# Input weights of a Mamba-2 and MLP kernel loaded by columns instead of by rows, the decay rates' exponential later, and the first blocks' steps in another order

## The edit

`in_proj` is loaded by columns, 512 to 1287 first and then 0 to 511, where it was loaded by its two halves of rows; `wi_split` waits for the first load and `wi_z` for the second. ScalarE's `rates` (table load and exponential of `a_log`) stands behind `wi_split`, `wi_z` and `xn_split:1`, VectorE's behind `wo_split`. Further steps of `FIRST` are re-ordered on all engines, of which the diff shows the start of ScalarE's and VectorE's and parts of the rest. `ORDER` and `LAST` stay.

```diff
 FIRST, act:
-        rates:0 wi_split:0 wi_z:0 dq:0 wo_split:0 xn_split:1 dq:1 dl:0 dq:2 dq:3 dl:1 dq:4 dl:2 taps:3 dl:3 dq:5
-        dt_bias:1 gate:3 gate:4 taps:4 dl:4 taps:5 gate:5 silu:3 silu:4 dq:6 dq:7 dq:8 silu:5 decay_sums:4
-        decay_matrix:4 exps:1 dl:5 decay_sums:5 decay_matrix:5 decay_sums:6 decay_matrix:6 decay_sums:7
+        wi_split:0 wi_z:0 xn_split:1 rates:0 dq:0 wo_split:0 dq:1 dq:2 dl:0 dq:3 dl:1 dq:4 dq:5 dl:2 taps:3 dq:6
+        dl:3 gate:3 gate:4 dl:4 dt_bias:1 taps:4 dq:7 dq:8 dq:9 dl:5 taps:5 gate:5 silu:3 silu:4 silu:5
+        decay_sums:4 decay_matrix:4 exps:1 decay_sums:5 decay_matrix:5 decay_sums:6 decay_matrix:6 decay_sums:7
...
 FIRST, dve:
-        stats1:1 xn:1 rates:0 wi_split:0 wo_split:0 dq:0 scale:0 wo_lo:0 dq:1 dl:0 stats1:0> scale:1 xn:0> dq:2
-        xn_split:1 scale:2 dl:1 dq:3 dq:4 scale:3 scale:4 dt_bias:1 conv:3 softplus:1 conv:4 decays:1 conv:5
-        sums:1 dq:5 dl:4 scale:5 dq:6 dq:7 dq:8 dl:5 scale:6 gb_copy:1 dl:3 xdt:2 yoff:2 decayed_products:2
+        stats1:1 xn:1 wi_split:0 wo_split:0 rates:0 dq:0 wo_lo:0 dq:1 scale:0 stats1:0> scale:1 xn:0> dq:2
+        xn_split:1 scale:2 dl:1 dq:3 dq:4 scale:3 scale:4 dt_bias:1 dq:5 conv:3 dl:4 scale:5 softplus:1 conv:4
+        decays:1 conv:5 sums:1 dq:6 dl:5 dq:7 dq:8 dq:9 dl:3 gb_copy:1 scale:6 decayed_products:2 xdt:2 yoff:2
...
@@ -468,8 +467,9 @@
             load_x(0, 1)
-            for k in range(KD):
-                sp.dma_start(wi_raw[:, k, :], in_proj[P * k:P * k + P, :]).then_inc(wi_loaded[k], 16)
+            rows = in_proj.rearrange("(k p) n -> p k n", p=P)
+            sp.dma_start(wi_raw[:, :, DI:], rows[:, :, DI:]).then_inc(wi_loaded[0], 16)
+            sp.dma_start(wi_raw[:, :, 0:DI], rows[:, :, 0:DI]).then_inc(wi_loaded[1], 16)
@@ -583,12 +583,12 @@
             def wi_split(i, par, _):
-                for k in range(KD):
-                    act.wait_ge(wi_loaded[k], 16)
+                act.wait_ge(wi_loaded[0], 16)
                 act.activation(wi[:, 0, :, XBC:], wi_raw[:, :, DI:DI + CONV], ACT.Copy).then_inc(wi_hi, 1)
                 act.activation(wi[:, 0, :, DI:XBC], wi_raw[:, :, DI + CONV:], ACT.Copy).then_inc(wi_hi, 1)
 
             def wi_z(i, par, _):
+                act.wait_ge(wi_loaded[1], 16)
                 act.activation(wi[:, 0, :, 0:DI], wi_raw[:, :, 0:DI], ACT.Copy).then_inc(wi_hi, 1)
```

More of the change, by code:

```diff
@@ L106 @@
         xtr:3 out:2 yo:3 yd:3 st:3 yt:3 out:3 z:0> z:1> ip:0> ip:1> x1t:1 ip:2> z:2> cs:0> gu:0 ct:0> seg:0>
[L107 to L110, removed]
@@ L111 @@
-        dn:13 st:3> out:3> z:0>> z:1>> dn:14 ip:0>> ip:1>> dn:15 x1t:1> ip:2>> z:2>>""",
-    "act": """
-        rates:0 wi_split:0 wi_z:0 dq:0 wo_split:0 xn_split:1 dq:1 dl:0 dq:2 dq:3 dl:1 dq:4 dl:2 taps:3 dl:3 dq:5
-        dt_bias:1 gate:3 gate:4 taps:4 dl:4 taps:5 gate:5 silu:3 silu:4 dq:6 dq:7 dq:8 silu:5 decay_sums:4
-        decay_matrix:4 exps:1 dl:5 decay_sums:5 decay_matrix:5 decay_sums:6 decay_matrix:6 decay_sums:7
-        decay_matrix:7 dl:6 gb_copy:1 dq:9 dq:10 xn_split:0> square:2 yt_split:2 dl:7 dq:11 dl:8 yt_split:3
-        square:3 dl:9 dl:10 dl:11 gate:0> gate:1> taps:0> dt_bias:0> x1_split:1 taps:1> taps:2> gate:2> gelu:0
+        seg:1> seg:2> gu:1 gb:0> xtr:0> gu:2 dn:0 gu:3 yo:0> seg:3> yd:0> st:0> dn:1 dn:2 yt:0> xtr:1> gu:4 gu:5
@@ new lines @@
+        dn:3 yo:1> out:0> yd:1> xt:1> gu:6 dn:4 st:1> yt:1> gu:7 dn:5 gu:8 dn:6 ip:3> out:1> z:3> z:4> gu:9
+        gu:10 ip:4> dn:7 dn:8 ip:5> z:5> cs:1> ct:1> seg:4> seg:5> gu:11 seg:6> seg:7> dn:9 dn:10 gb:1> yo:2>
+        xtr:2> gu:12 gu:13 xt:0>> yd:2> st:2> dn:11 yt:2> gu:14 xtr:3> out:2> yo:3> dn:12 yd:3> gu:15 yt:3>
+        dn:13 st:3> x1t:0> out:3> z:0>> z:1>> ip:0>> ip:1>> x1t:1> dn:14 dn:15 ip:2>> z:2>>""",
+    "act": """
+        wi_split:0 wi_z:0 xn_split:1 rates:0 dq:0 wo_split:0 dq:1 dq:2 dl:0 dq:3 dl:1 dq:4 dq:5 dl:2 taps:3 dq:6
+        dl:3 gate:3 gate:4 dl:4 dt_bias:1 taps:4 dq:7 dq:8 dq:9 dl:5 taps:5 gate:5 silu:3 silu:4 silu:5
+        decay_sums:4 decay_matrix:4 exps:1 decay_sums:5 decay_matrix:5 decay_sums:6 decay_matrix:6 decay_sums:7
+        decay_matrix:7 dl:6 gb_copy:1 xn_split:0> square:2 dq:10 yt_split:2 dq:11 dl:7 dl:8 dl:9 yt_split:3
+        square:3 dl:10 dl:11 gate:0> gate:1> taps:0> dt_bias:0> x1_split:1 taps:1> taps:2> gate:2> gelu:0
@@ L120 @@
         gelu:3 square:0> split:3 yt_split:0> gelu:4 split:4 gelu:5 split:5 xn_split:1> gelu:6 yt_split:1>
[L121 to L124, removed]
@@ L125 @@
-        split:14 x1_split:0> yt_split:3> split:15 square:3> dt_bias:0>> gate:0>> taps:0>> gate:1>> x1_split:1>
-        taps:1>> taps:2>>""",
-    "dve": """
-        stats1:1 xn:1 rates:0 wi_split:0 wo_split:0 dq:0 scale:0 wo_lo:0 dq:1 dl:0 stats1:0> scale:1 xn:0> dq:2
-        xn_split:1 scale:2 dl:1 dq:3 dq:4 scale:3 scale:4 dt_bias:1 conv:3 softplus:1 conv:4 decays:1 conv:5
-        sums:1 dq:5 dl:4 scale:5 dq:6 dq:7 dq:8 dl:5 scale:6 gb_copy:1 dl:3 xdt:2 yoff:2 decayed_products:2
[L131 to L134, removed]
-        stats1:1> xdt:1> yt_split:0> xn:1> inter:4 decayed_products:1> inter:5 yoff:1> stats2:0> ydiag:1> ln2:0>
[L136 to L141, removed]
@@ new lines @@
+        square:1> split:6 gelu:7 split:7 gelu:8 split:8 taps:3> gelu:9 gate:3> gate:4> dt_bias:1> taps:4>
+        gelu:10 silu:3> split:9 taps:5> split:10 silu:4> gate:5> silu:5> decay_sums:4> decay_matrix:4>
+        decay_sums:5> exps:1> decay_matrix:5> decay_sums:6> decay_matrix:6> decay_sums:7> decay_matrix:7>
+        gelu:11 gelu:12 split:11 gb_copy:1> split:12 xn_split:0>> gelu:13 square:2> yt_split:2> split:13 gelu:14
+        gelu:15 split:14 yt_split:3> x1_split:0> split:15 square:3> gate:0>> gate:1>> taps:0>> dt_bias:0>>
@@ new lines @@
+        x1_split:1> taps:1>> taps:2>>""",
+    "dve": """
+        stats1:1 xn:1 wi_split:0 wo_split:0 rates:0 dq:0 wo_lo:0 dq:1 scale:0 stats1:0> scale:1 xn:0> dq:2
+        xn_split:1 scale:2 dl:1 dq:3 dq:4 scale:3 scale:4 dt_bias:1 dq:5 conv:3 dl:4 scale:5 softplus:1 conv:4
+        decays:1 conv:5 sums:1 dq:6 dl:5 dq:7 dq:8 dq:9 dl:3 gb_copy:1 scale:6 decayed_products:2 xdt:2 yoff:2
+        dl:2 decayed_products:3 ydiag:2 state:2 xn_split:0> scale:7 dq:10 xdt:3 yt_split:2 dl:0 dq:11 scale:8
+        scale:9 yoff:3 stats2:2 ydiag:3 ln2:2 dl:7 yt_split:3 scale:10 state:3 stats2:3 scale:11 dt_bias:0>
+        ln2:3 dl:6 x1n:2 x1n:3 conv:0> softplus:0> x1_split:1 conv:1> decays:0> conv:2> sums:0> dl:10 inter:0
+        dl:8 dl:11 dl:9 gb_copy:0> inter:1 decayed_products:0> inter:2 xdt:0> yoff:0> ydiag:0> state:0> inter:3
+        stats1:1> xdt:1> yt_split:0> xn:1> inter:4 decayed_products:1> inter:5 yoff:1> stats2:0> ydiag:1> ln2:0>
+        yt_split:1> inter:6 state:1> xn_split:1> inter:7 inter:8 stats2:1> dt_bias:1> ln2:1> inter:9 conv:3>
+        softplus:1> conv:4> inter:10 decays:1> conv:5> sums:1> stats1:0>> gb_copy:1> decayed_products:2> xn:0>>
+        decayed_products:3> inter:11 xdt:2> inter:12 yoff:2> xn_split:0>> ydiag:2> state:2> inter:13 x1n:0>
+        x1n:1> yt_split:2> inter:14 xdt:3> yoff:3> stats2:2> ydiag:3> ln2:2> yt_split:3> state:3> inter:15
+        x1n:2> stats2:3> dt_bias:0>> ln2:3> x1_split:0> x1n:3> conv:0>> fin:0 x1_split:1> softplus:0>> ln4:0""",
@@ L142 @@
     "pool": """
         stats1:1 wi_split:0 stats1:0> xdt:2 yoff:2 xdt:3 yoff:3 stats2:2 ln2:2 stats2:3 ln2:3 split:0 split:1
-        xdt:0> split:2 yoff:0> split:3 stats1:1> xdt:1> split:4 yoff:1> split:5 stats2:0> ln2:0> split:6 split:7
-        split:8 stats2:1> stats1:0>> split:9 split:10 xdt:2> yoff:2> split:11 split:12 ln2:1> split:13 xdt:3>
-        yoff:3> stats2:2> ln2:2> split:14 stats2:3> ln2:3> split:15 fin:0""",
+        xdt:0> split:2 yoff:0> split:3 stats1:1> xdt:1> split:4 yoff:1> split:5 stats2:0> split:6 split:7
@@ L147 @@
+        split:8 ln2:0> stats2:1> stats1:0>> split:9 split:10 xdt:2> yoff:2> split:11 split:12 ln2:1> split:13
+        xdt:3> yoff:3> stats2:2> ln2:2> split:14 stats2:3> ln2:3> split:15 fin:0""",
 }
```

## The computation

```python
x = x + layernorm(mamba2(layernorm(x)))
x = x + layernorm(ffn(layernorm(x)))

def mamba2(u):                       # d_inner 512, 8 heads of 64, state 128, conv of 4 taps
    z, xBC, dt = split(u @ in_proj)  # in_proj: 256 x 1288, columns z 0:512, x B C 512:1280, dt 1280:1288
    x, B, C = split(silu(causal_conv1d(xBC, conv_w) + conv_b))
    dt = softplus(dt + dt_bias)
    A = -exp(A_log)                  # 8 numbers, the decay rates
    Y = chunked_scan(x * dt, exp(cumulative sums of dt * A), B, C) + x * D
    y = Y * silu(z)
    return (y * rsqrt(mean(y * y) + eps) * norm_w) @ out_proj        # out_proj: 512 x 256

def ffn(x):                          # three weights of 2048 x 256, 4-bit codes times scales
    return (gelu_tanh(x @ Wg.T) * (x @ Wu.T)) @ Wd.T
```

## Where the time went without the edit

| | before |
|---|---|
| median of 3 runs | 1010.66 us |
| the profiled execution | 1011.39 us, span 1009.7 us |
| PE busy | 922.0 us (91%) |
| PE weight load busy | 808.8 us (80%) |
| DVE busy | 791.9 us (78%) |
| ACT busy | 594.4 us (59%) |
| POOL busy | 338.1 us (33%) |

### Its profile

The page is one execution under the profiler, slowest core; times in us unless marked ns, Lnnn a source line. Parts: engine busy times, 40 slices in busy tenths (PEclk is TensorE's granted clock), DMA queues, the critical chain, the costliest instruction groups (busy, mean ns, idle before and its releaser), DMA issues.

```text
span 1009.7 us, 17011 instructions
## 1 busy us (share of the span) xinstructions
PE 922.0 (91%) x6048; PEld 808.8 (80%) x6048; DVE 791.9 (78%) x2079; ACT 594.4 (59%) x1010; POOL 338.1 (33%) x346
## 2 busy tenths in 40 slices
PE   0547797999999999999999999999999999999987
PEld 0436696888888888888888888888888898888887
DVE  4988776898878978798879978798879888887132
ACT  4774957574737666574737665574738565672222
POOL 2022242334242424334252424334152524233232
PEclk9967898999999999999999999999999999999999
DMA  7300000000000000000000000000000000000000
GB/s 230 115 1 11 1 12 1 12 11 2 11 1 32 1 11 1 12 22 1 12 1 32 2 11 1 12 22 1 12 1 32 1 12 1 1 22 1 1 22 11
DMA packets 13828, 17.64 MB, mean 17 GB/s; under 512 B 1712, under 2 KB 10416, under 8 KB 13744
## 3 DMA queue, kind: packets, MB, share of 16 engines
q1 hardware_dynamic: 12880, 16.53, 5.1%
q10 hardware_dynamic: 864, 0.03, 0.1%
HBM read 12.36 MB, written 4.19 MB: 16 GB/s over the span
## 4 chain that ended last, share of the span: by engine, by line
PE 75%; DVE 12%; ACT 6%; issue 4%; DMA 1%; POOL 1%; ACTq 0%; POOLq 0%; DVEq 0%
PE fb L1077 29%; PE mb L1077 15%; PE db L1077 15%; DVE xc L886 6%; PE mb L1187 5%; PE mb L1178 3%; PE mb L1196 3%; PE mb L1170 2%; PE mb L1202 1%; ACT lmat L635 1%; ACT L702 1%; DMA dsk<-in_d_skip 1%; PE mb L1134 1%; DVE raw L877 1%; PE mb L1160 1%
## 5 line engine op out<-in xcount | busy, mean ns | idle before, releaser
L573 POOL TENSOR_TENSOR hl<-hid,hl 128x512 fp32r<-128x512 f32 (+1 forms) x144 | 169.6, 1179 | 412.7 <-ACT hl L709 412.6
L1077 PE MATMUL fb<-x1t,wg 128*128 128x512 f32 (+1 forms) x864 | 215.5, 385 | 5.4 <-DVE x1t L988 5.4
L1077 PE MATMUL db<-wd,hl 128*128 128x256 f32 x1536 | 217.4, 290 | 2.5 <-POOL hl L573 2.5
L1077 PEld LDWEIGHTS db<-wd,hl 128*128 128x128 f32 x1536 | 197.9, 189 | 18.0 <-issue 10.7
L1077 PE MATMUL fb<-x1t,wu 128*128 128x512 f32 (+1 forms) x864 | 206.7, 375 | 3.4 <-ACT hid L702 3.4
L1077 PEld LDWEIGHTS fb<-x1t,wu 128*128 128x128 f32 x864 | 154.0, 193 | 37.0 <-ACT hid L702 5.2
L1077 PEld LDWEIGHTS fb<-x1t,wg 128*128 128x128 f32 x864 | 146.1, 192 | 30.3 <-DVE x1t L988 6.6
L994 DVE TENSOR_TENSOR hid<-fb,hid 128x512 f32<-128x512 f32 (+1 forms) x144 | 90.2, 627 | 75.5 <-PE fb L1077 67.5
L709 ACT ACTIVATE hl<-hid 128x512 fp32r<-128x512 f32 (+1 forms) x144 | 83.4, 580 | 105.3 <-DVE hid L994 78.9
L886 DVE SCALAR_TENSOR_TENSOR xc<-raw,cw,xc 128x256 f32<-128x256 f32 x288 | 132.8, 529 | 10.8 <-ACT xc L655 9.7
L702 ACT ACTIVATE hid<-fb 128x512 f32<-128x512 f32 (+1 forms) x144 | 78.2, 548 | 86.5 <-PE fb L1077 82.7
(11 more groups left out here) (149 smaller groups left out, 1411.7 us busy)
## 6 DMA issues: line engine op xcount, KB each, us to landing
xin<-in_u SPq DMA_DIRECT2D x16, 256.0 KB, 2.8
out<-xb SPq DMA_DIRECT2D x16, 256.0 KB, 2.2
wi_raw<-in_in_proj SPq DMA_DIRECT2D x2, 644.0 KB, 6.3
wg_raw<-in_packed SPq DMA_DIRECT2D x4, 256.0 KB, 12.2
wg_raw<-in_scales SPq DMA_DIRECT2D x4, 256.0 KB
wu_raw<-in_packed SPq DMA_DIRECT2D x4, 256.0 KB, 12.0
wu_raw<-in_scales SPq DMA_DIRECT2D x4, 256.0 KB
wd_raw<-in_packed SPq DMA_DIRECT2D x4, 256.0 KB, 11.8
```

What stands on the lines that cost most here:

```text
L573: pool.tensor_tensor(hl[:, hs, n % 2, 1, :], hid[:, hs, n % 2, :], hl[:, hs, n % 2, 0, :].bitcast(F32), ALU.subtract).then_inc(s["lo"], 1)
L1077: last = pe.matmul(ps, lhs(a, k), rhs(b, k), start=start and n == 0, stop=stop and n == len(todo) - 1, skip_group_check=check)
```

## Measured

Change in run time: -0.41%.

The kernel after the change takes 1006.63 us (median of 5 runs, 1005.66 to 1007.14) against 1010.66 us for the kernel before in the same session: 4.0 us less, a ratio of 0.9959 with a 95% interval of 0.9945 to 0.9972, that is 0.4% less (0.28% to 0.55%). The time lies inside the predicted range, 0.8 us above the predicted 1005.8 us. The profiled execution took 1006.96 us with a span of 1005.2 us, 4.5 us less than the span before.

A forecast was written before the change was run, and what follows sets the result against it. The prediction took ScalarE's wait for the small loads, holding back VectorE, to bound the start. 1010.7 - 5.0 (earlier scaling) + 0.5 (waits) = 1006.2 us, with a lean to gain 1005.8 us; range 1002.0 to 1009.0 us.

The forecast's parts named there:

- The cause: Start of ScalarE: waiting for the last small load until 12.88 us leaves some 5 us idle, holding back VectorE and the first projection.
- The next limit: VectorE's scaling of the output weights: needs small loads (12.9 us) and output weights (13.5 us), so comes 5.0 us earlier.
- the 0.5 us allowed: Behind the scaling: words and scales of the first pieces arrive just in time, with 0.5 us of waits for them.
- The low-part subtraction that left the way to the first projection: `dl:0`, about 1 us, leaves the way to the first projection but has to be done later.
- the lead is handed on to the loop: After the start: VectorE is busy 43.91 of 50 us from 60 to 110 us, PE follows, and the loop's order is unchanged.
- The other re-orderings: Rest of the changed order: up to 2 us either way, with a slight lean to a gain, 1006.2 to 1005.8 us.
- The way to the other side: Ahead of the first MLP block: an extra table load and shifted weight pieces open a wait, 1013 us; slower by over 0.2%, 0.08.

## Looking back

### Why the prediction was right, and where its terms were off

The prediction was 1005.8 us (1002.0 to 1009.0) with a chance of 0.80 for faster; measured were 1006.63 us against 1010.66.

**The cause was the named one.** It said that ScalarE stands at the head of its list for the last small load, holding back the input weights that have long landed, and that moving the decay rates' exponential behind them frees the start. That is the main cause: with this move alone the kernel took 1008.15 us against 1011.11 (ratio 0.9967), about 3.0 of the 4.0 us, and with all else of the change but this move undone it took 1009.27 us (ratio 0.9985), so that the move on top of the rest is worth about 2.6 us.

**The next limit was the right one, a little early.** It said that the scaling of the output weights would come 5.0 us earlier, at 13.5 us, bounded by their landing. VectorE did wait for that landing, 3.29 us, but until 12.65 us, so the step came 5.87 us earlier. Landings move between executions: the last small load took from 8.0 to 9.7 us from its issue in the profiles of these kernels. Behind it, the wait for the first piece's words, which ScalarE unpacks for VectorE, costs VectorE 1.01 us at 14.89 us and lowers the lead to 4.7 us (19.57 minus 14.89), more than the 0.5 us allowed. The low-part subtraction that left the way to the first projection (`dl:0`, 1.1 us) brings it back, and the first projection comes 5.75 us earlier, where about 5 were forecast.

**Two things at the start were not seen.** In the kernel before VectorE's subtraction of only 16 columns took 2.31 us (16.28 to 18.59 us) while GpSimd's subtraction ran from 15.60 to 18.57 us. In each of the five traces where the two meet it takes 2.31 or 2.32 us, and 0.17 us in the three where VectorE's comes first: VectorE stands until GpSimd's operation is over. In the profile of the kernel after this is avoided, because the z columns land later and GpSimd starts at 9.70 us, after VectorE's 9.20 us. The margin is thin: in the profile of the kernel with the two TensorE steps `dn:0` and `dn:14` put back, loaded by columns as well, GpSimd started first, at 8.87 against 9.14 us, and the subtraction took 2.31 us again. It cost nothing there, as the output weights landed only after it, at 11.8 us. The Trainium skill, "SBUF — State Buffer", section "Who interferes with whom", says that a VectorE instruction with two SBUF inputs contends with a GpSimd instruction that reads SBUF, and that the ports which the two share are "an exclusive lock"; the traces agree, with 2.31 against 0.17 us. Second, with `in_proj` loaded by rows and the exponential moved, the ScalarE step waits for two loads, and its table load of 1.28 us started only at 8.87 us, when a load had landed; with one load to wait for it ran at 3.75 us, in idle time. The Trainium skill, "Perfetto Trace Analysis", section "Identifying Dependency Chains", says that an instruction waiting on several engines may get separate wait instructions put in front of it. Here the two waits are for two DMA loads; that one of them stands ahead of the table load would fit the trace, and no run here shows it.

**What the loads by columns are worth depends on the order behind them.** Loads by columns start the split of the weights 4.0 us earlier when only the exponential is moved, and that kernel goes from 1008.15 to 1006.64 us, a likely 1.5 us whose intervals overlap. With the new order loads by rows give 1007.38 us and the same ratio, 0.9959, as loads by columns, since VectorE's wait for the output weights takes up the difference.

**The step that missed: "the lead is handed on to the loop".** The lead of 5.75 us at the first projection is 6.65 us at 115 us, but 5.2 us at 126 us and 4.2 to 4.4 us from 204 us on. The larger part, 1.5 us, goes between the scan's product of B and C (`gb:0>`) and its first output product (`yo`), which are 7.24 us apart instead of 5.76 us. The new order sets the MLP's first down product (`dn:0`) from ahead of `gb:0>` to between the two, behind the MLP's third tile. Two things are seen there. TensorE works 3.94 of the 8 us ahead of `gb:0>` instead of 4.82 and is granted 0.69 of its clock over the next 7.3 us, at the lower of its two levels (1.2 GHz) until about 113 us and at 2.4 GHz from then on; the matmuls at the lower clock make about 1.2 of the 1.5 us. And ScalarE's third `split`, which `yo` waits for by way of the decay matrix, has to wait for `dn:0` to leave its buffer, which makes the other 0.3 us; both are estimates from the one trace. The kernel before, with the old place, had 1.00 of its clock in the same stretch, 5.8 us long:

```profile
107.20:115.20 8.00, 4.82 (x33) 4.21 (x33) 7.30 (x15) 7.49 (x17) 1.12 (x1) 0.79 0.00 0
115.20:121.00 5.80, 4.46 (x35) 4.08 (x35) 3.51 (x6) 4.76 (x12) 2.14 (x2) 1.00 0.00 0
```

With only `dn:0` put back into its old place, the profile kept its lead at 6.25 us and ended 6.1 us ahead. All three profiled kernels with the new place lose 1.3 to 1.5 us there, the four others with the old place none. That the place of `dn:0` is what keeps the clock down isn't shown, though: the clock fell ahead of either place (at about 102.8 and 103.9 us), and with `dn:0` put back it had returned before 107.4 us, ahead of `dn:0` at 107.43 us. So where in the work the fall comes, which differs between executions (1.2 and 0.4 us ahead of the MLP's second tile in these two, with the same steps up to there), stays an untested rival. What the step is worth in the median is not settled either: 1005.99 us with runs from 1004.34 to 1007.92, too near 1006.63. The remaining 0.8 to 1.0 us are lost up to 204 us. Filling the layernorm's wait with `dn:14` again didn't give them back (1007.01 us; the wait reappeared as 0.74 us ahead of the next MLP product), and their cause stays open.

**The other re-orderings** were counted as up to 2 us either way with a lean to a gain. In the profiles they are ahead when the MLP starts (6.8 us of lead at its first matmul, 4.7 us in the kernel with the old order but the moved exponential and the column loads) and behind by 204 us (4.2 against 4.7 us). The first of these isn't sure: two kernels with the new order and the same steps up to there had 6.4 and 4.3 us of lead at that matmul. On the whole they bring nothing that can be measured: 1006.64 us and a ratio of 0.9955 without them, 1006.63 us and 0.9959 with them, in two sessions.

**The way to the other side** was one table load more on ScalarE that opens a wait. The kernel after has three table loads of ScalarE more than the one before (140 against 137; one of them comes with the moved exponential, as the kernel with that move alone has 138), and the first cumulative sum has a lead of only 4.9 us, 0.8 us under that of the first projection; 13 us later, at the first `gb`, the lead is 6.3 us, so no wait of that kind reached the end.

**The sum.** Its 5.0 us for the earlier scaling measured 5.9, its 0.5 us of waits for pieces 1.2 (1.0 us of waiting, and VectorE's small step for the decay rates, which now stands there), and `dl:0` out of the way gave the 1.1 us that it had only mentioned: 5.75 us at the first projection. The loss on the way to the loop, 1.3 us from there to the end, had no term, and left 4.4 us in the profile and 4.0 us in the median, where 4.9 were forecast. That the total came within 0.8 us owes something to luck: the start gave more than it was forecast to, a loss that nobody had foreseen took more than that back, and the last 0.4 us of the forecast were a lean without a row behind it.

### What to carry to other kernels

An in-order engine makes everything behind a step wait for that step's data. Put a step whose data come late and are needed late (here 8 numbers whose load was counted with five others in one semaphore) behind those whose data are there, and look for the next limit before pricing the move. Then follow the lead point by point from the start to the loop: a step that is moved out of an idle stretch can come to stand, by way of a buffer, in front of another engine's work, and a lead of one profile can be the clock of that one execution; so read it from several profiles. Compare a change of parts before crediting the whole: here the kernel with the moved step and the split load alone was as fast as that with the re-ordered tables on top (ratios of 0.9955 and 0.9959).

### What the runs showed of the hardware that was not expected

- A VectorE subtraction of 16 columns with both inputs in SBUF took 2.31 us beside a GpSimd subtraction and 0.17 us without; GpSimd's own took 2.55 to 2.97 us where they met and 2.34 us where they didn't.
- The granted clock of TensorE in the first 100 us differs between executions, and the lead with it. Two kernels whose steps are the same up to about 188 us (the new order with `dn:0`, and with `dn:0` and `dn:14`, put back) were granted 0.67 and 0.61 over 60 to 80 us and started the MLP 2.1 us apart. The kernel before spread over 3.2 us in 16 runs of one session, though its order of work is fixed.
- The last of six small loads, 4 KB in all, took 8.0 to 9.7 us from issue to landing while the large loads ran, and those of the input weights by rows landed at 7.3 us in one profile and at 8.9 us in another.
